# Relation sweep of a four-layer graph network: one fetch of positions per step, and the messages at another place in VectorE's step

## The edit

The positions of a turn are laid into one row of a table, `starts`: four of step m, four of step m-1, two of step m-2. One fetch, `load_row`, replaces the three; it makes no tests of bounds at run time. `load_next` and `load_last` fetch only in the turns after the last step. The table is filled before the sweep, after each pass and in each cycle. In VectorE's order `messages` comes first, ahead of `first_maxima`; in ScalarE's order `exps` comes ahead of `copy_tags`. `typed_quad` takes the memory of `r.neg_lo`.

```diff
+ROW_STARTS = 2 * HALF + 2
+
+def fill_starts(dve, starts, top_base, quad_base, filled):
+    rows = starts[:, :].rearrange("a (m k) -> a m k", k=ROW_STARTS)
+    tops, quads = top_base[:, :].rearrange("a (m k) -> a m k", k=HALF), quad_base[:, :].rearrange("a (m k) -> a m k", k=2)
+    dve.tensor_copy(rows[:, 0:M, 0:HALF], tops).then_inc(filled, 1)
+    dve.tensor_copy(rows[:, 1:M + 1, HALF:2 * HALF], tops).then_inc(filled, 1)
+    dve.tensor_copy(rows[:, 2:M + 2, 2 * HALF:ROW_STARTS], quads).then_inc(filled, 1)
...
-                       [(2, members), (3, typed_hot), (1, copy_tags), (3, exps)],
+                       [(2, members), (3, typed_hot), (3, exps), (1, copy_tags)],
...
+            dve.memset(starts[:, :], 0).then_inc(filled, 1)
...
+            fill_starts(dve, starts, top_base, quad_base, filled)
+            dve.wait_ge(filled, 4)
...
-            def top_starts(m, s, pair, step, q, c):
-                starts_of[2] = load_starts(nc, mybir.EngineType.DVE, top_base, m, 0, HALF, GX - GW)
-            def tall_starts(m, s, pair, step, q, c):
-                starts_of[3] = load_starts(nc, mybir.EngineType.DVE, top_base, m, 0, HALF, GX - GW)
-            def sum_starts(m, s, pair, step, q, c):
-                starts_of[4] = nc.values_load_multi_w_load_instructions(quad_base[0:1, bass.ds(m * 2, 2)], engines=[mybir.EngineType.DVE], min_val=0, max_val=NP - 1)[1]
+            def load_starts_of(row):
+                _, values = nc.values_load_multi_w_load_instructions(starts[0:1, bass.ds(row * ROW_STARTS, ROW_STARTS)],
+                                                                     engines=[mybir.EngineType.DVE], min_val=0, max_val=NP - 1,
+                                                                     skip_runtime_bounds_check_because="groups and nodes, wrapped by whole passes")
+                tops = [nc.s_assert_within(v, 0, GX - GW, skip_runtime_bounds_check_because="groups of nodes moved by whole passes")
+                        for v in values[0:2 * HALF]]
+                starts_of[2], starts_of[3], starts_of[4] = tops[0:HALF], tops[HALF:], values[2 * HALF:]
+            def load_row(m, s, pair, step, q, c):
+                load_starts_of(m)
+            def load_next(m, s, pair, step, q, c):
+                if isinstance(m, int) and m == M - 1:
+                    load_starts_of(M)
+            def load_last(m, s, pair, step, q, c):
+                if isinstance(m, int) and m == M - 1:
+                    load_starts_of(M + 1)
...
-                       [(2, top_starts), (2, first_maxima), (4, messages), (0, turned_hot), (3, tall_starts), (2, last_maxima), (3, make_tall), (1, scores), (4, sum_starts),
-                        (1, split), (1, mismatch), (3, make_hot), (3, gaps), (4, accumulate)], next_pass, next_cycle)
+                       [(4, messages), (2, load_row), (3, load_next), (4, load_last), (2, first_maxima), (0, turned_hot), (2, last_maxima), (3, make_tall),
+                        (1, scores), (1, split), (1, mismatch), (3, make_hot), (3, gaps), (4, accumulate)], next_pass, next_cycle)
```

More of the change, by code:

```diff
@@ L1776, in relation_sweep @@
         top_base, node_base, wrap = (mem.sb(n, [1, U], I32) for n in ("top_base", "node_base", "wrap"))
+        starts, filled = mem.sb("starts", [1, (M + 2) * ROW_STARTS], I32), mem.sem("filled")
+        refilled = mem.sem("refilled")
         quad_base, quad_wrap = mem.sb("quad_base", [1, QN], I32), mem.sb("quad_wrap", [1, QN], I32)
@@ L1785, in relation_sweep @@
         typed = mem.two("typed", [P, G, R * QV])
-        typed_quad = mem.sb("typed_quad", [P, T])
+        typed_quad = r.neg_lo
         hot = mem.two("hot", [P, G, QV])
@@ L2023, in _ @@
             dve.wait_ge(starts_set, 3)
+            dve.wait_ge(filled, 1)
+            fill_starts(dve, starts, top_base, quad_base, filled)
+            dve.wait_ge(filled, 4)
             dve.sem_inc(best_done, 4)
@@ L2178, in next_pass @@
                 dve.wait_ge(starts_moved, n * 7 + 7)
+                fill_starts(dve, starts, top_base, quad_base, refilled)
+                dve.wait_ge(refilled, n * 3 + 3)
                 dve.tensor_scalar(look_rung[:, :], look_rung[:, :], float(V), None, ALU.add).then_inc(rung_back, 1)
@@ L2190, in next_cycle @@
                 dve.wait_ge(starts_set, c * 3 + 6)
+                fill_starts(dve, starts, top_base, quad_base, filled)
+                dve.wait_ge(filled, c * 3 + 7)
                 dve.wait_ge(moved, c * (R + 2) + (2 * R + 8))
```

## What the kernel has to compute

```python
for r in range(4):                                   # relations
    h = (x @ W[r]).reshape(N, 4, 32)                 # heads
    e = leaky_relu(einsum(h[src], attn_src[r]) + einsum(h[dst], attn_dst[r]), 0.2)
    e_max = maximum(segment_max(where(edge_type == r, e, -1e30), dst), 0)
    e_exp = where(edge_type == r, exp(e - e_max[dst]), 0)
    alpha = e_exp / (segment_sum(e_exp, dst)[dst] + 1e-8)
    out  += segment_sum(alpha[:, :, None] * h[src], dst)
out = layernorm(out + bias + x) * gamma + beta
```

## Where the time went without the edit

| | us |
|---|---|
| median of 3 runs | 2734.6 (2733.67 to 2740.53) |
| profiled execution, its own time | 2742.95 |
| its span in the profile | 2741.0 |
| stretch 1880 to 2620, inside the sweep: VectorE busy | 491.86 of 740 |
| same stretch: TensorE busy | 458.27 of 740 |
| same stretch: ScalarE busy | 391.33 of 740 |
| same stretch: GpSimd busy | 340.15 of 740 |

### Profiler output for the unedited kernel

How to read it: one execution, slowest core, us unless ns; L and a number is a source line. 1 busy time by engine, 2 the same in 40 slices (tenths; PEclk the granted TensorE clock), 3 DMA queues, 4 the chain that set the end, 5 groups by cost and what they waited for, 6 DMA issues and landing times. The chain is left out here.

```text
span 2741.0 us, 48615 instructions
## 1 busy us (share of the span) xinstructions
PE 1895.8 (69%) x12113; PEld 1327.9 (48%) x12113; DVE 1755.4 (64%) x4707; ACT 1352.8 (49%) x2645; POOL 1337.1 (49%) x1337
## 2 busy tenths in 40 slices
PE   3888999977466766766799996356666666666653
PEld 1767877754344444544365563134444444444431
DVE  5777777775666766766733313366666666666668
ACT  2665666544533333332677672455555555555530
POOL 2777777755377777774201000354444444444412
PEclk9565555566666565565899997655555555565565
DMA  4443434435122222222757561522222222222100
GB/s 134 118 117 113 116 113 117 113 86 190 43 59 55 58 57 56 59 55 87 248 171 218 177 195 33 113 61 49 48 48 50 47 49 48 48 49 49 46 8 24
DMA packets 189383, 241.63 MB, mean 88 GB/s; under 512 B 89812, under 2 KB 139031, under 8 KB 189003
## 3 DMA queue, kind: packets, MB, share of 16 engines
q1 hardware_dynamic: 142667, 130.38, 16.1%
q0 software_dynamic: 46592, 109.98, 15.4%
HBM read 200.66 MB, written 39.56 MB: 88 GB/s over the span
## 5 line engine op out<-in xcount | busy, mean ns | idle before, releaser
L667 POOL DMA_INDIRECT rows<-h_table,idx x416 | 406.4, 977 | 448.9 <-DVE msg L2150 321.1
L667 POOL DMA_INDIRECT rows<-row_table,idx x416 | 400.3, 962 | 170.7 <-issue 131.5
L667 POOL DMA_INDIRECT kv<-kv_table,idx x416 | 393.7, 947 | 136.0 <-issue 129.9
L780 PE MATMUL ps_a<-key_hot,low_hot 128*128 128x396 bf16 (+1 forms) x832 | 328.1, 575 | 175.0 <-DVE grid L789 175.0
L1901 ACT ACTIVATE member<-ps_m 128x512 bf16<-128x512 f32 x312 | 186.2, 597 | 292.4 <-DVE best L2083 292.3
L1641 PE MATMUL ps<-t,counts 128*128 128x384 bf16 x1875 | 312.6, 331 | 23.8 <-DVE t L1654 17.7
L2083 DVE TENSOR_REDUCE best<-ps_m 128x2 f32<-128x512 f32 x312 | 196.1, 684 | 132.2 <-PE ps_m L1960 69.5
L1618 ACT ACTIVATE counts<-raw,scale 128x2560 bf16<-128x2560 uint8 (+1 forms) x105 | 228.8, 2197 | 95.3 <-PE ps L1641 90.6
L780 PEld LDWEIGHTS ps_a<-key_hot,low_hot 128*128 128x128 bf16 x832 | 108.0, 141 | 340.5 <-DVE grid L789 195.9
L770 ACT ACTIVATE low_hot<-apart 128x1024 bf16<-128x1024 f32 x104 | 109.9, 1057 | 327.3 <-PE ps_a L780 325.2
L1960 PE MATMUL ps_m<-tagged_t,spread 76*128 76x512 bf16 x312 | 160.7, 620 | 159.6 <-ACT member L1901 93.2
(11 more groups left out here) (371 smaller groups left out, 3358.8 us busy)
## 6 DMA issues: line engine op xcount, KB each, us to landing
raw<-a_bytes SPq DMA_DIRECT2D x90, 640.0 KB, 4.0
a_bytes<-grid SPq DMA_DIRECT2D x6, 1792.0 KB, 15.2
typed_row<-typed_row SPq DMA_DIRECT2D x52, 192.0 KB
a_bytes<-grid SPq DMA_DIRECT2D x6, 1408.0 KB, 13.4
kv<-kv_table,idx POOLq DMA_INDIRECT x416
rows<-row_table,idx POOLq DMA_INDIRECT x416, 2.5
rows<-h_table,idx POOLq DMA_INDIRECT x416
h_table<-out SPq DMA_DIRECT2D x20, 330.0 KB, 5.3
```

The source lines that it names most:

```text
L667: pool.indirect_dma_start(rows[:, j, :], None, table, bass.IndirectOffsetOnAxis(idx[:, j:j + 1], 0)).then_inc(rows_in, 16)
L780: last = pe.matmul(a.ps[u][:, 0:a.width], a.low_hot[k][:, (u * QE + j) * P:(u * QE + j + 1) * P], a.key_hot[k][u][:, j, :], start=j == 0, ...
```

## A guess before measuring

VectorE was taken to bound the relation sweep; 2.6 us less 0.4 us, times 52 steps, saves 114 us, less 2 us for filling the table, giving 2622 us, 8 times in 10 between 2585 and 2665.

## Timing with the edit

Change in run time: -4.0%.

The kernel with the change takes 2626.5 us (median of 4 runs, 2622.08 to 2628.67), the kernel before 2735.6 us in the same set of runs. The ratio is 0.9597, with a 95% interval of 0.9578 to 0.9615: 109 us less. The profiled execution took 2628.67 us, its span is 2626.9 us.

The account below looks back on a forecast made before the run.

Parts of the forecast that it names:

- VectorE bounds the sweep: In the relation sweep, VectorE was said to run almost without a break, except where it fetches starting positions into registers.
- the long wait ahead of the first maxima: VectorE's 1.52 us wait after the last accumulation, claimed to be ended by a fetch of four tested values, not the matmuls.
- moving the messages into the gap ahead of the first maxima: In VectorE's step, placed and msg move into the first gap; about 1.45 us of each step was to disappear.
- the wait of 1.15 us before the split scores: VectorE's wait for a fetch of two tested values before the split; its 1.15 us per step was to disappear.
- the one fetch of ten values shows 0.4 us behind `msg`: VectorE's fetch after msg is issued: msg covers 1.2 us, an estimated 0.4 us per step stays visible.
- ScalarE's later copy into `tagged_t`: The copy, started some 0.9 us later behind two exponent activations, was to lose nothing, with a thin margin.
- The way to slower: If fetches cost by value, ten cost 5.7 us, 4.5 uncovered, against 2.6 gained per step: about 2830 us; slower 0.05.
- the move and the merging make the gain: In VectorE's step, moved messages were to save about 1.45 us and the vanished wait before the split 1.15 us.
- the 2.6 us that it counted as removed from a step: VectorE's idle time in each of 52 steps: about 1.45 us before the first maxima plus 1.15 us before the split.

## Afterwards

### Why the prediction came near, and which of its terms were wrong

The main cause of the gain is that VectorE's instruction stream lost ten run-time tests of bounds per step. With nothing but these tests left out, the kernel before went from 2740.7 to 2651.9 us (ratio 0.968), 85 of the 103 us that the sweep lost with the whole change. With the tests put back into the whole change it took 2786 us, more than before any change. With the tests gone, the new orders took another 15 us off the sweep, and merging three fetches into one about 3 us. Merging brought so little because every second fetch of ten values was a long one: with the rows padded to twelve positions, the sweep fell by another 32 us.

Point by point:

- That VectorE bounds the sweep and that its fetches, and not the matmuls named by the profile, end the long wait ahead of the first maxima: borne out. The waits of VectorE in the sweep fell from 191 to 82 us at unchanged busy time, and the sweep by 103 us; the sum forecast 114 us less in the sweep and a time of 2622 us, and 2626.5 us were measured.
- That moving the messages into the gap ahead of the first maxima takes 1.45 us out of each step: this step failed as a term of its own. With the two new orders alone the kernel took 2749 us, 0.3% more than before. `msg` can hide one fetch per step; in the old order it hid the second, in the new one the first, and the second then stood open for 1.1 us. The move pays only because what it has to hide became short: ahead of an untested merged fetch it was worth 50 us of the sweep.
- That the wait of 1.15 us before the split scores, which was a fetch of two tested values, vanishes: it did. But leaving out the two tests there already took this wait to 0.58 us, without any merging.
- That the one fetch of ten values shows 0.4 us behind `msg`: mis-sized. It showed about 0.62 us on average (37.1 us of waits ahead of the first maxima, less 5.0 us that stayed when all fetches were short, in 52 steps), and in two forms: nothing where the fetch took 1.07 us, 1.27 us where it took 2.30 us. On average a fetch took 1.68 us, near the 1.6 us that the forecast implies, but the cover that a short one leaves unused is lost to the long one. The long ones are those of rows that do not begin at a multiple of 16 bytes: with rows of twelve positions all fetches took 1.07 us, and the kernel 2602.8 us, a ratio of 0.950.
- That ScalarE's later copy into `tagged_t` costs nothing: borne out. In one step of the trace after, it began at 2302.61, before `msg` did at 2303.56, and its first matmul ran under `msg`. With rows of twelve, and the copy as late as in the whole change, the waits ahead of the first maxima were gone from the steady steps.
- The way to slower, ten values at 0.57 us each, mixed up two prices. A value of the row of ten costs 0.11 or 0.23 us to fetch, by where the row begins, and 0.28 us to test. The tests were the larger part, and the change drops them.
- That the move and the merging make the gain: this is the cause that the prediction had wrong. It called the fetches tested, but gave the dropped tests no term of their own. Its sum came near partly by luck: the 2.6 us that it counted as removed from a step were mostly made of tests, and they went with the tests. 2.6 less the 0.62 us that showed is 1.98 us, and the sweep lost 1.99 us per step.

The two profiled spans differ by 114 us, the sweeps by 103. Of the rest, 7.7 us lie ahead of the sweep: its first `hot_t` came at 1763.8 before and at 1756.1 after. This does not follow the change: with rows of twelve the first `hot_t` came at 1764.4, and with only the tests left out of the kernel before at 1756.2. What makes the difference stays open. From the first `hot_t` to the end, the profiled execution took 977.2 us before and 870.8 us after, 106 us less.

### What to carry to other kernels

Read the sequencer's rows of the engine that bounds a stage: here fetched positions cost by their tests (0.28 us each), by where the table's row begins (1.07 or 2.30 us for ten) and by whether a long instruction hides the fetch, and the idle time that they caused was booked on another engine. Leave out tests of bounds that hold by construction, and pad rows of a table of positions to a multiple of 16 bytes (from 40 to 48 bytes here, which took the ratio from 0.960 to 0.950). A long instruction hid one fetch here: before counting on moving it, ask what it hid where it stood.

### What was not expected of the hardware

The time of a TENSOR_LOAD into VectorE's registers did not go by the number of values alone. Four values took 0.34 us from starts at multiples of 16 bytes; two values, 8 bytes, took 0.53 us at every start, more than four; ten took 1.07 us from a multiple of 16 bytes and 2.30 us from 8 bytes beside one. The tables' own addresses were not read; that they begin at a multiple of 16 bytes is concluded from the run with rows of twelve. No run here varied the number of values at one start, so how the load goes within stays open.

The Trainium skill, "Runtime: NRT & Kernel Launch", section "Instruction fetch mechanics", puts a TENSOR_LOAD at about 200 ns per register, also for many, where it budgets the runtime's own loads. The rows of this case are near that where the row is off a multiple of 16 bytes (2.30 us for ten, 0.23 us each); they are lower where it is not (0.11 us each for ten, 0.09 us for four), and there the measurement decides.

A fetch began about when the instruction ahead of it began, not when it ended (2113.7 beside 2113.79 for a `msg` of 1.22 us). The Trainium skill, "Perfetto Trace Analysis", section "DVE / Act Engine Instruction (TENSOR_ADD, Activation, etc)", says that the sequencer pushes an engine's instruction into a queue and goes on to the next one; the trace agrees, and this is why `msg` can hide a fetch at all.

The jump back to the head of the loop's body cost VectorE some 3 us each time (36.1 us in 12 waits of the kernel after, and 34.3 to 41.9 us in 11 waits in the four other versions that begin their step with `placed` and `msg`).
